# First norm chunk by chunk and four PSUM banks for the first group's items in a Mamba-2 layer with an int4-style FFN

## The chip, the cores and the metric

The kernel runs as one program on the 8 cores of one Trainium2 chip. Each core computes 128 of the 1024 output tokens and shares nothing with the others. The metric is the device time of the slowest core in microseconds (us). The 491.35 us before are the median of 3 runs (486.96 to 493.68).

PE is TensorE, PEld its weight loads, DVE VectorE, ACT ScalarE, POOL GpSimd, SP SyncE, whose queue issues all the transfers here. Each engine works through its own list of instructions in order.

## The reference, cut to what matters

```python
# x: (2, 512, 512); H = 128 heads of 64, G = 8 groups of 16 heads, state 128, chunks of 128 tokens
h = x * rsqrt(mean(x*x) + EPS) * norm_w                   # the first norm
proj = h @ in_proj_w.T                                    # gate | hid, B, C | dt
hBC = silu(causal_conv(hBC, conv_w, conv_b))              # 4 taps
dt = softplus(dt + dt_bias); A_full = -exp(A_log) * dt
A_cs = cumsum(A_full)                                     # within chunks
M = (C B^T) * exp(segsum(A_full))                         # scores, then M @ (hid*dt)
y = M @ (hid*dt) + C @ state * exp(A_cs) + Dp * hid
y = rmsnorm_by_group(y * silu(gate)) * gnorm_w
x = layernorm(x + x + y @ out_proj_w.T)
x = layernorm(x + (silu(x @ Wg) * (x @ Wu)) @ Wd)         # Wg, Wu, Wd dequantized from int32
```

## The kernel before, in words

A core gets a window of 512 tokens: its own chunk of 128 is the last (c = 3), the three before it feed the state. The work runs in three stages: the first norm with the dt steps, eight groups, the FFN. Every product of two float32 operands is made as three bf16 products (`three`, L439): ACT writes the high part of an operand, POOL or DVE the rest.

**Weights.** SP loads units of 128x1024 float32 (512 KB) into a ring of five slots (`load_unit`, L312; a slot is free once ACT and POOL have split its former unit). ACT's `split_unit` (L905) makes the high part, POOL's (L1826) the low one. Units 0 to 3 are split before the loop. Of group 0, unit 0 holds h0 and h1, unit 1 h2 and h3, unit 2 h4 and h5, unit 3 B and C, units 4 and 6 g0, unit 5 h6 and h7, units 7 and 8 g1; units 9, 10 and 11 are group 1's h0 to h5 (`UNITS`, L60).

**First norm.** x arrives in four chunks. ACT squares and sums each (L1044). DVE doubles the own chunk for the residual (L1535), then makes the mean squares of all four chunks at once (L1537), POOL raises all four to the power -0.5 (L1891), DVE scales the four chunks (L1541). PE transposes into `banks[0]` to `banks[3]`, k outside and c inside (L647 to L651), so that bank 0 is whole once its fourth transpose, of chunk 3, is done. ACT and DVE make hT from the banks (L1054, L1545). ACT splits units 0 and 1 before it makes hT, units 2 and 3 behind it.

**dt steps.** PE multiplies hT with w_dt (48 matmuls of 128 columns, L657 to L662) into bank 6, DVE adds the bias (L1554), ACT makes softplus (L1071 to L1073), DVE the steps (L1560, L1561) and later the log decays in three bf16 parts (`log_decays`, L1563). From these PE makes sums over tokens (`cumsums`, L628).

**Items.** A group has twelve: h0, h1, h2, h3, B, C, h4, h5, g0, h6, h7, g1 (`ITEMS`). For each PE makes twelve matmuls (`item`, L449) into one of two banks, `bP[n % 2]`, that is `banks[0]` and `banks[1]` in turn (`item_bank`, L229). It waits first for whoever reads the item before the last, of the same bank: DVE's convolution (`conv`, L1324, three instructions that read the bank) or ACT's silu of a gate (`silu_gate`, L955). ACT starts each convolution with the first tap (`tap`, L913). `banks[2]` and `banks[3]` hold tokens transposed back (`hid_tokens`, L538) and y; the first to use them for group 0 are hid_tokens(0, 0) and (0, 1), behind item h7.

**Order.** The loops over s write each engine's list by hand and overlap three groups: items of group s, states and scores of s - 1, output projection of s - 2. In PE's list `cumsums` stands between h3 and B of group 0, `b_channels` between h5 and g0. SP stores the exponents' parts to DRAM (L405) behind the load that waits for the split of unit 11, and loads them back spread over heads (L364); PE's decay_logs(0, 0) waits for that.

Of the kernel before, what the change touches and what calls it, by code (L numbers as in the profile page):

```python
# [37 lines left out]
NC = len(CONV)  # L38
UNITS_IN = [("h0", "h1"), ("h2", "h3"), ("B", "C"), ("h4", "h5"), ("g0", 0), ("g0", 1), ("h6", "h7"), ("g1", 0), ("g1", 1)]
# [84 lines left out]
def program(nc, ctx, x, w_in, w_dt, convp, gnorm, norm_w, dt_bias, a_log, d_skip, past_mask, w_out,  # L124
# [104 lines left out]
    def item_bank(n):  # L229
        return bP[n % 2], n - 2  # L230
# [64 lines left out]
    with nc.Block() as block:  # L295

        @block.sync
        def _(sp):
# [68 lines left out]
            for c in range(CH):  # L367
                sp.dma_start(xt[:, c, :], x[c * P:(c + 1) * P, :]).then_inc(ld_x[c], 16)
            sp.dma_start(nw[:, :], norm_w).then_inc(S["ld_par"], 16)
            sp.dma_start(wdt_f, w_dt).then_inc(S["ld_wdt"], 16)  # L370
            load_unit(0)
            load_unit(1)
            sp.dma_start(cparam[:, :, :, :].rearrange("p g a b -> p (g a b)"), convp).then_inc(S["ld_par"], 16)
            sp.dma_start(dbias[:, :], dt_bias.broadcast_to([P, H])).then_inc(S["ld_bc"], 16)
            sp.dma_start(alog[:, :], a_log.broadcast_to([P, H])).then_inc(S["ld_bc"], 16)
            sp.dma_start(dsk[:, :], d_skip.broadcast_to([P, H])).then_inc(S["ld_bc"], 16)
            sp.dma_start(pmask[:, :], past_mask).then_inc(S["ld_bc"], 16)
            sp.dma_start(gn[:, :], gnorm).then_inc(S["ld_bc"], 16)
            for n in range(2, RW):
                load_unit(n)  # L380
            for n in range(RW, AHEAD + RW):
                load_unit(n)
# [55 lines left out]
        def _(pe):  # L438
# [10 lines left out]
            def item(g, i):  # L449
# [197 lines left out]
            for k in range(KD):  # L647
                for c in range(CH):
# [4 lines left out]
            pe.wait_ge(S["act_wdt"], 1)  # L653
            pe.wait_ge(S["pool_wdt"], 1)
            pe.wait_ge(S["act_h"], KD)
            pe.wait_ge(S["dve_h"], KD)
            for c in range(CH):  # L657
# [4 lines left out]
            mm.then_inc(S["pe_dt"], 1)  # L662
# [94 lines left out]
            for s in range(0, G - 1):  # L757
# [10 lines left out]
                if s == 0:  # L768
                    cumsums()
# [19 lines left out]
                if s == 0:  # L789
                    b_channels()  # L790
# [113 lines left out]
        def _(act):  # L904
# [137 lines left out]
            for c in range(CH):  # L1042
# [4 lines left out]
            act.wait_ge(S["ld_wdt"], 16)  # L1047
            act.activation(wdt_b[:, 0:KD * H], wdt_f, ACT.Copy).then_inc(S["act_wdt"], 1)
            for n in range(2):
                split_unit(n)  # L1050
            act.wait_ge(S["ld_par"], 32)
            for k in range(KD):
                act.wait_ge(S["pe_xt"], k + 1)
                act.activation(hT[:, 0, k, :], banks[k][:, :], ACT.Copy, scale=nw[:, k:k + 1]).then_inc(S["act_h"], 1)  # L1054
            for n in range(2, AHEAD):
                split_unit(n)
# [7 lines left out]

            act.wait_ge(S["ld_bc"], 16 * 5)
            act.activation(ealog, alog[:, :], ACT.Exp).then_inc(S["act_el"], 1)
# [60 lines left out]
            for s in range(-2, G - 1):  # L1127
# [6 lines left out]
                if s == 0:  # L1134
                    log_dt()
                hi("p", p, 4)
                hi("p", p, 6)
                if s == -2:
                    softplus()
# [12 lines left out]
                if s == 0:  # L1152
                    weights()
# [169 lines left out]
        def _(dve):  # L1323
# [210 lines left out]
            dve.wait_ge(ld_x[PAST], 16)  # L1534
            dve.tensor_scalar(acc[:, :], xt[:, PAST, :], 2.0, None, ALU.mult).then_inc(S["dve_acc0"], 1)  # L1535
            dve.wait_ge(S["act_sq0"], CH)
            dve.tensor_scalar(ms0[:, :], ms0[:, :], 1.0 / D, EPS, ALU.mult, ALU.add).then_inc(S["dve_ms0"], 1)  # L1537
            dve.wait_ge(S["pool_rs0"], 1)
            dve.wait_ge(S["dve_acc0"], 1)
            for c in range(CH):  # L1540
                dve.tensor_scalar(xt[:, c, :], xt[:, c, :], rs0[:, c:c + 1], None, ALU.mult).then_inc(S["dve_xn"], 1)  # L1541
            dve.wait_ge(S["ld_par"], 32)
            for k in range(KD):
# [7 lines left out]
            def dt_bias_added():  # L1551
                dve.wait_ge(S["pe_dt"], 1)
# [51 lines left out]
            dt_bias_added()  # L1604
# [46 lines left out]
            for s in range(-1, G - 1):  # L1651
# [4 lines left out]
                if s == 0:  # L1656
                    log_decays()
# [7 lines left out]
                if s == -1:  # L1665
                    steps_positive()
# [10 lines left out]
                if s == 0:  # L1677
                    state_weights()
# [11 lines left out]
                if s == 0:  # L1690
                    exponents_a()
# [13 lines left out]
                if s == 0:  # L1705
                    exponents_b()
                    mv_copied()
# [117 lines left out]
        def _(pool):  # L1825
# [29 lines left out]
            def group_rstd(g):  # L1855
                if not 0 <= g < G:
# [23 lines left out]
                               pattern=[[0, HG], [1, P]], channel_multiplier=-2).then_inc(S["pool_const"], 1)  # L1880

# [7 lines left out]
            pool.wait_ge(S["pool_const"], 3)  # L1889
            pool.wait_ge(S["dve_ms0"], 1)  # L1890
            pool.tensor_tensor(rs0[:, :], ms0[:, :], mhalf[:, :], ALU.pow).then_inc(S["pool_rs0"], 1)  # L1891
            pool.wait_ge(S["act_wdt"], 1)
            pool.tensor_tensor(wdt_b[:, KD * H:2 * KD * H], wdt_f, wdt_b[:, 0:KD * H], ALU.subtract).then_inc(S["pool_wdt"], 1)
            for n in range(4):
                split_unit(n)
            pool.affine_select(out=mask[:, :], in_=mask[:, :], compare_op=ALU.is_ge, fill=0.0, base=0,
                               pattern=[[1, P]], channel_multiplier=-1).then_inc(S["pool_tri"], 1)
            pool.wait_ge(S["pool_tri"], 1)
            pool.tensor_copy(upto[:, :], mask[:, :]).then_inc(S["pool_tri"], 1)
            pool.tensor_tensor(after[:, :], onesb[:, :], mask[:, :], ALU.subtract).then_inc(S["pool_tri"], 1)  # L1900
            pool.wait_ge(S["pool_ident"], 1)
            pool.tensor_copy(identb[:, :], ident[:, :]).then_inc(S["pool_tri"], 1)
            for n in range(4, AHEAD):
                split_unit(n)
# [12 lines left out]
            pick_heads(0)  # L1917
            pick_heads(1)
            pick_heads(2)
# [8 lines left out]
            for s in range(-1, G - 2):  # L1928
# [186 lines left out]
```

## Time and profile before

| | |
|---|---|
| median of 3 runs | 491.35 us (486.96 to 493.68) |
| profiled execution | 488.76 us; longest span 486.9 us (core 4) |
| spans of cores 0 to 7 | 477.8, 480.3, 483.9, 479.4, 486.9, 480.7, 485.8, 481.2 us |
| busy on core 4 | PE 438.5 us (90%), DVE 396.0 (81%), ACT 379.7 (78%), POOL 373.6 (77%), weight loads 241.7 (50%) |
| chain that ended last | PE 49%, DVE 16%, ACT 10%, POOL 7%, issue 7%, DMA 7%, SP's queue 3% |
| DMA | 71.33 MB, mean 146 GB/s |

A timeline row gives start, duration, engine, line, operation, what is written from what, how many instructions are merged in it, and in brackets how long the engine had been idle and who released it. Clock is the granted TensorE clock as a share of 2.4 GHz.

### The profile page before, as it was taken

Reading aid. Unit: us, or ns where it says so; the run is one execution under the profiler, and the core shown is the slowest. Engines: PE = TensorE matmul, PEld = TensorE weight load, DVE = VectorE, ACT = ScalarE, POOL = GpSimd, SP = SyncE. Lnnn points to the kernel's source line nnn. Section 1 sums busy time; section 2 is a strip of 40 time slices with the busy share of each in tenths; the row PEclk is TensorE's granted clock in tenths of the full one; section 3 lists DMA queues with packets and bytes.
Section 4 is the critical chain, followed back from the end, with each engine's and each line's share of the span. In section 5 each row is a group of like instructions: output and inputs, shape, how many; then the busy total and the mean of one; then the engine's idle time right before and its main releaser. Section 6 shows DMA issues by size and latency. Waiting matters only on the chain.

```text
span 486.9 us, 8595 instructions; the slowest of 8 cores (477.8 to 486.9 us)
## 1 busy us (share of the span) xinstructions
PE 438.5 (90%) x2867; PEld 241.7 (50%) x2914; DVE 396.0 (81%) x639; ACT 379.7 (78%) x610; POOL 373.6 (77%) x245
## 2 busy tenths in 40 slices
PE   0877897999899979999899999999999998969985
PEld 0633444455445544555445545554565554528662
DVE  3385686897999789989997968797888779985794
ACT  4664895897999599789968999799899889726331
POOL 5691682899599949996889699969989999964150
PEclk9988998999999989999989999999999999997999
DMA  7832373249352925283526453725535454244210
GB/s 212 239 102 103 101 227 92 88 133 272 95 176 93 295 89 174 89 293 96 175 88 226 139 174 128 227 92 175 194 114 172 135 174 122 85 161 160 85 45 22
DMA packets 24379, 71.33 MB, mean 146 GB/s; under 512 B 6147, under 2 KB 6957, under 8 KB 24336
## 3 DMA queue, kind: packets, MB, share of 16 engines
q1 hardware_dynamic: 24336, 70.78, 45.7%
q8 instruction: 24, 0.39, 0.3%
q14 instruction: 19, 0.16, 0.1%
HBM read 70.09 MB, written 0.67 MB: 145 GB/s over the span
## 4 chain that ended last, share of the span: by engine, by line
PE 49%; DVE 16%; ACT 10%; POOL 7%; issue 7%; DMA 7%; SPq 3%; POOLq 0%; ACTq 0%; DVEq 0%
PE bank L442 14%; PE bank L443 14%; PE bank L441 14%; DMA wst<-w_in 6%; DVE hid L1339 5%; POOL wr L1829 5%; PE bank L546 3%; ACT yhl L1028 2%; DVE yhl L1467 1%; ACT hid L936 1%; ACT wr L911 1%; DVE fst L1489 1%; PE bank L678 1%; POOL mh L1836 1%; DVE x2f L1386 1%
## 5 line engine op out<-in xcount | busy, mean ns | idle before, releaser
L1829 POOL TENSOR_TENSOR wr<-wst,wr 128x1024 bf16<-128x1024 f32 x104 | 223.9, 2170 | 23.4 <-ACT wr L911 23.4
L1339 DVE SCALAR_TENSOR_TENSOR hid<-bank,cparam,hid 128x511 f32<-128x511 f32 (+2 forms) x192 | 142.9, 746 | 32.2 <-ACT hid L936 27.6
L441 PE MATMUL bank<-hT,wr 128*128 128x512 bf16 (+1 forms) x310 | 113.2, 369 | 8.2 <-DVE hid L1339 5.5
L911 ACT ACTIVATE wr<-wst 128x1024 bf16<-128x1024 f32 x104 | 108.1, 1053 | 11.2 <-DMA wst<-w_in 8.4
L443 PE MATMUL bank<-hT,wr 128*128 128x512 bf16 (+1 forms) x318 | 115.7, 368 | 0.3
L442 PE MATMUL bank<-hT,wr 128*128 128x512 bf16 (+1 forms) x314 | 114.6, 369 | 0.5
L1845 POOL TENSOR_TENSOR x<-x2f,x 128x512 bf16<-128x512 f32 x48 | 55.6, 1159 | 39.9 <-ACT x L1009 39.8
L936 ACT ACTIVATE hid<-bank,cparam 128x512 f32<-128x512 f32 x64 | 49.6, 776 | 22.7 <-PE bank L443 22.4
L441 PEld LDWEIGHTS bank<-hT,wr 128*128 128x128 bf16 x320 | 31.8, 99 | 41.9 <-DVE hid L1339 8.1
L443 PEld LDWEIGHTS bank<-hT,wr 128*128 128x128 bf16 x320 | 31.7, 99 | 35.1 <-issue 1.9
L442 PEld LDWEIGHTS bank<-hT,wr 128*128 128x128 bf16 x320 | 31.7, 99 | 31.5 <-issue 1.6
L1836 POOL TENSOR_TENSOR mh<-mf,mh 128x512 bf16<-128x512 f32 x32 | 40.5, 1274 | 2.4 <-ACT mh L997 2.4
L1386 DVE TENSOR_TENSOR x2f<-bank,w_state 128x512 f32<-128x512 f32 x48 | 32.5, 681 | 8.0 <-PE bank L546 4.4
L943 ACT ACTIVATE hid<-hid 128x512 f32<-128x512 f32 x64 | 37.4, 623 | 1.7 <-DVE hid L1339 1.5
L546 PE MATMUL bank<-ident,hid 128*128 128x128 f32 x256 | 37.1, 278 | 1.5 <-DVE x2f L1386 0.6
L546 PEld LDWEIGHTS bank<-ident,hid 128*128 128x128 f32 x256 | 30.8, 144 | 10.2 <-issue 3.7
L1009 ACT ACTIVATE x<-x2f 128x512 bf16<-128x512 f32 x48 | 30.1, 628 | 0.7 <-DVE x2f L1386 0.7
L441 PE MATMUL bank<-wr,hT 128*128 128x512 bf16 x63 | 24.6, 390 | 4.2 <-DVE hid L1339 4.2
L443 PE MATMUL bank<-wr,hT 128*128 128x512 bf16 x64 | 24.9, 389 | 0.3
L443 PE MATMUL bank<-wr,yhl 128*128 128x512 bf16 x64 | 24.3, 379 | 0.2
L442 PE MATMUL bank<-wr,yhl 128*128 128x512 bf16 x61 | 23.1, 379 | 0.6 <-issue 0.3
L441 PE MATMUL bank<-wr,yhl 128*128 128x512 bf16 x57 | 21.6, 379 | 2.0 <-DVE yhl L1467 2.0
(275 smaller groups left out, 939.0 us busy)
## 6 DMA issues: line engine op xcount, KB each, us to landing
wst<-w_in SPq DMA_DIRECT2D x72, 512.0 KB, 4.2
wst<-w_out SPq DMA_DIRECT2D x32, 512.0 KB, 3.7
fst<-wgu SPq DMA_DIRECT2D x8, 512.0 KB, 5.8
wst<-wgu SPq DMA_DIRECT2D x6, 512.0 KB, 4.0
fw<-sgu SPq DMA_DIRECT2D x4, 512.0 KB, 8.0
wst<-wdn SPq DMA_DIRECT2D x4, 512.0 KB, 3.9
fst<-wdn SPq DMA_DIRECT2D x3, 512.0 KB, 4.5
hid<-x SPq DMA_DIRECT2D x4, 256.0 KB, 3.7
```

The costliest lines, as they stand in the source:

```text
L441: pe.matmul(out_ap, a_hi, b_hi, start=first, stop=False)
L442: pe.matmul(out_ap, a_hi, b_lo, start=False, stop=False)
L443: return pe.matmul(out_ap, a_lo, b_hi, start=False, stop=last)
L546: mm = pe.transpose(token_bank("t", t)[:, i * P:(i + 1) * P], hid[:, g % 2, half * NB // 2 + i, c * P:(c + 1) * P], ident[:, :])
L911: act.activation(wr[:, 0, n % RS, :], wst[:, r % RW, :], ACT.Copy).then_inc(S["act_Wh"], 1)
L936: act.activation(o, src, ACT.Identity, bias=cparam[:, g, i, 4:5], scale=cparam[:, g, i, 3:4]).then_inc(S["act_tap"], 1)
L943: act.activation(o, o, ACT.Silu).then_inc(S["act_hs"], 1)
L1339: dve.scalar_tensor_tensor(out=o, in0=src, scalar=cparam[:, g, i, 3 - d:4 - d], in1=o, op0=ALU.mult, op1=ALU.add).then_inc(S["dve_tap"] if ...
L1386: dve.tensor_tensor(heads(x2f[:, i % 2, :]), heads(token_bank("t", t)[:, :]), half_heads(wst8[:, c, :], g, half), ALU.mult).then_inc(S["dv ...
L1829: pool.tensor_tensor(wr[:, 1, n % RS, :], wst[:, RAW_AT["unit", n] % RW, :], wr[:, 0, n % RS, :], ALU.subtract).then_inc(S["pool_Wl"], 1)
L1836: pool.tensor_tensor(mh[:, 1, qs, :].rearrange("p h i -> p (h i)"), mf[:, q % 2, :], mh[:, 0, qs, :].rearrange("p h i -> p (h i)"), ALU.su ...
L1845: pool.tensor_tensor(x2[:, 1, c, hs], x2f[:, i % 2, :], x2[:, 0, c, hs], ALU.subtract).then_inc(S["pool_X2l"], 1)
```

## The change

The lists of the engines that the loops wrote for the steps before s = 2 (POOL: before s = 1) are written out call by call, in the same order. What differs is below; SP issues the same transfers in the same order.

First norm: ACT waits for its square of chunk c - 2 only. DVE makes a mean square and POOL a power for each chunk, and DVE's list interleaves them with the doubling and the scalings. PE transposes with c outside and k inside, and signals each bank at chunk 3. The four parts of the steps signal one by one, and DVE waits for all four. POOL's powers stand ahead of w_dt's low part and the splits, as the one power did.

Group 0: its items use four banks by `FIRST_BANKS`. item waits, for group 0, until hT is done, and the first users of the token banks wait for the convolution of h5.

```diff
+FIRST_BANKS = [0, 1, 2, 3, 0, 1, 2, 3, 0, 1, 0, 1]
     def item_bank(n):
-        return bP[n % 2], n - 2
+        if n >= NI:
+            return bP[n % 2], n - 2
+        before = [m for m in range(n) if FIRST_BANKS[m] == FIRST_BANKS[n]]
+        return banks[FIRST_BANKS[n]], before[-1] if before else -1
...
 # PE, in item()
+                if g == 0:
+                    pe.wait_ge(S["act_h"], KD)
+                    pe.wait_ge(S["dve_h"], KD)
 # PE, in bank_ready()
                 if before is None:
+                    pe.wait_ge(S["dve_conv"], conv_done(0, "h5"))
                     return
...
-            for k in range(KD):
-                for c in range(CH):
-                    pe.wait_ge(S["dve_xn"], c + 1)
+            def x_channels(c):
+                pe.wait_ge(S["dve_xn"], c + 1)
+                for k in range(KD):
                     mm = pe.transpose(banks[k][:, c * P:(c + 1) * P], xt[:, c, k * P:(k + 1) * P], ident[:, :])
-                mm.then_inc(S["pe_xt"], 1)
+                    if c == CH - 1:
+                        mm.then_inc(S["pe_xt"], 1)
...
 # ACT
+            def square_x(c):
                 act.wait_ge(ld_x[c], 16)
+                if c >= 2:
+                    act.wait_ge(S["act_sq0"], c - 1)
                 act.activation(gate[:, 0, (c % 2) * D:(c % 2 + 1) * D], xt[:, c, :], ACT.Square, accum_out=ms0[:, c:c + 1]
                                ).then_inc(S["act_sq0"], 1)
-                act.wait_ge(S["act_sq0"], c + 1)
...
 # DVE
+            def mean_square_x(c):
+                dve.wait_ge(S["act_sq0"], c + 1)
+                dve.tensor_scalar(ms0[:, c:c + 1], ms0[:, c:c + 1], 1.0 / D, EPS, ALU.mult, ALU.add).then_inc(S["dve_ms0"], 1)
+
+            def x_normed(c):
+                dve.wait_ge(S["pool_rs0"], c + 1)
+                if c == PAST:
+                    dve.wait_ge(S["dve_acc0"], 1)
                 dve.tensor_scalar(xt[:, c, :], xt[:, c, :], rs0[:, c:c + 1], None, ALU.mult).then_inc(S["dve_xn"], 1)
...
             def dt_bias_added():
-                dve.wait_ge(S["pe_dt"], 1)
+                dve.wait_ge(S["pe_dt"], CH)
...
+            mean_square_x(0)
+            mean_square_x(1)
+            own_doubled()
+            x_normed(0)
+            mean_square_x(2)
+            x_normed(1)
+            mean_square_x(3)
+            x_normed(2)
+            x_normed(3)
+            h_lo(0)
...
 # POOL
-            pool.wait_ge(S["dve_ms0"], 1)
-            pool.tensor_tensor(rs0[:, :], ms0[:, :], mhalf[:, :], ALU.pow).then_inc(S["pool_rs0"], 1)
+            def x_rstd(c):
+                pool.wait_ge(S["pool_fill"], 2)
+                pool.wait_ge(S["dve_ms0"], c + 1)
+                pool.tensor_tensor(rs0[:, c:c + 1], ms0[:, c:c + 1], mhalf[:, 0:1], ALU.pow).then_inc(S["pool_rs0"], 1)
...
+            def triangle():
+                pool.wait_ge(S["dve_fill"], 4)
```

## Rows read from the trace of the kernel before

**Rows 1.** Cores: span from first to last instruction, mean granted TensorE clock.

```profile
core 4: 486.9 us, clock 0.975
core 6: 485.8 us, clock 0.985
```

**Rows 2.** Timeline (start, us, engine, what); core 0 twice, then core 5 twice.

```profile
193.63 0.74 DVE L1480 SCALAR_TENSOR_TENSOR acc<-bank,rs,acc 128x512 f32<-128x512 f32 x1
...
333.91 0.74 DVE L1480 SCALAR_TENSOR_TENSOR acc<-bank,rs,acc 128x512 f32<-128x512 f32 x1
...
195.95 0.74 DVE L1480 SCALAR_TENSOR_TENSOR acc<-bank,rs,acc 128x512 f32<-128x512 f32 x1
...
336.25 0.74 DVE L1480 SCALAR_TENSOR_TENSOR acc<-bank,rs,acc 128x512 f32<-128x512 f32 x1
```

**Rows 3.** Timeline of core 4, first norm; in brackets idle before and releaser.

```profile
7.85 0.43 DVE L1535 TENSOR_SCALAR acc<-hid 128x512 f32<-128x512 f32 x1 [5.42 <-DMA hid<-x]
8.99 1.03 POOL L1891 TENSOR_TENSOR rs<-ms,mhalf 128x4 f32<-128x4 f32 x1 [2.64 <-DVE ms L1537]
10.05 2.58 DVE L1541 TENSOR_SCALAR hid<-hid,rs 128x512 f32<-128x512 f32 x4 [1.21 <-POOL rs L1891]
...
12.68 1.06 ACT L911 ACTIVATE wr<-wst 128x1024 bf16<-128x1024 f32 x1 [0.23 <-DMA wst<-w_in]
12.68 3.00 PE L650 MATMUL bank<-ident,hid 128*128 128x128 f32 x13 [0.82 <-DVE hid L1541]
13.64 2.76 ACT L1054 ACTIVATE hT<-bank,nw 128x512 bf16<-128x512 f32 x4
...
17.34 0.22 PE L441 MATMUL bank<-mh,hT 128*128 128x128 bf16 x1 [1.66 <-DVE hT L1545]
```

**Rows 4.** Core 6: the scalings (ns min/median/max); ACT's timeline at hT.

```profile
L1541 DVE TENSOR_SCALAR hid<-hid,rs x4: 474/1854/2341, 10.7 to 16.5; 128x512 f32<-128x512 f32 x4
...
17.63 1.48 ACT L1054 ACTIVATE hT<-bank,nw 128x512 bf16<-128x512 f32 x2 [3.77 <-PE bank L650]
```

**Rows 5.** Windows (length, busy of each engine, clock, DMA): steps, core 4, then core 0.

```profile
17.30:20.20 2.90, 2.84 (x48) 2.81 (x50) 0.00 (x0) 0.64 (x1) 0.00 (x0) 1.00 1.00 325
...
17.50:22.60 5.10, 4.98 (x49) 4.96 (x50) 0.00 (x0) 1.93 (x3) 4.35 (x3) 1.00 0.91 294
```

**Rows 6.** Timeline of core 4, ACT: split of unit 3, first softplus step, tap h4.

```profile
20.86 1.06 ACT L911 ACTIVATE wr<-wst 128x1024 bf16<-128x1024 f32 x1 [0.24 <-DMA wst<-w_in]
...
22.02 0.58 ACT L1071 ACTIVATE x2f<-bank 128x512 f32<-128x512 f32 x1
...
47.45 0.78 ACT L936 ACTIVATE hid<-bank,cparam 128x512 f32<-128x512 f32 x1 [3.44 <-PE bank L443]
```

**Rows 7.** Timeline of core 4, DVE: convolutions of h2 and h3, of B.

```profile
34.54 4.61 DVE L1339 SCALAR_TENSOR_TENSOR hid<-bank,cparam,hid 128x511 f32<-128x511 f32 x6
40.76 2.31 DVE L1339 SCALAR_TENSOR_TENSOR btmp<-bank,cparam,btmp 128x511 f32<-128x511 f32 x3 [1.61 <-ACT btmp L936]
```

**Rows 8.** Timeline of core 4, PE: h2, cumsums, h4, exponents of group 0.

```profile
28.94 0.42 PE L441 MATMUL bank<-hT,wr 128*128 128x512 bf16 x1 [3.58 <-DVE hid L1339]
...
35.82 0.33 PE L637 MATMUL bank<-x,after 128*128 128x128 bf16 x3
...
43.13 0.61 PE L441 MATMUL bank<-hT,wr 128*128 128x512 bf16 x1 [2.53 <-DVE btmp L1339]
...
76.76 1.74 PE L522 MATMUL bank<-mv,sbt 128*128 128x512 bf16 x4 [2.35 <-DMA mv<-acs_parts]
```

**Rows 9.** Windows after the wait before h4: core 4, then core 0.

```profile
43.10:46.30 3.20, 3.17 (x8) 1.19 (x9) 1.91 (x7) 0.91 (x1) 2.12 (x1) 0.51 0.01 3
...
44.30:47.50 3.20, 3.20 (x15) 1.45 (x16) 1.84 (x7) 1.27 (x2) 2.13 (x1) 1.00 0.01 3
```

**Rows 10.** Windows, core 4: tap B to tap h7; units 7 to 11 on POOL.

```profile
39.95:59.67 19.72, 15.72 (x74) 6.95 (x73) 11.45 (x23) 14.18 (x20) 8.70 (x5) 0.91 0.24 76
52.90:67.70 14.80, 13.86 (x69) 6.61 (x69) 10.92 (x21) 12.42 (x20) 13.27 (x8) 1.00 0.67 197
```

More of the change, by code:

```diff
@@ L755, in x1_sums @@
                 mm.then_inc(S["pe_xg"], 1)
-            for s in range(0, G - 1):
+            x_channels(0)
+            x_channels(1)
+            x_channels(2)
+            x_channels(3)
+            steps(0)
+            steps(1)
+            steps(2)
+            steps(3)
+            item(0, 0)
+            item(0, 1)
+            item(0, 2)
+            item(0, 3)
+            cumsums()
+            item(0, 4)
+            item(0, 5)
+            item(0, 6)
+            item(0, 7)
+            b_channels()
+            item(0, 8)
+            item(0, 9)
+            item(0, 10)
+            hid_tokens(0, 0)
+            hid_tokens(0, 1)
+            item(0, 11)
+            item(1, 0)
+            item(1, 1)
+            scores(0)
+            hid_tokens(0, 2)
+            item(1, 2)
+            item(1, 3)
+            decay_logs(0, 0)
+            decay_logs(0, 1)
+            decay_logs(0, 2)
+            decay_logs(0, 3)
+            hid_tokens(0, 4)
+            item(1, 4)
+            hid_tokens(0, 5)
+            item(1, 5)
+            hid_tokens(0, 6)
+            states(0, 0)
+            item(1, 6)
+            item(1, 7)
+            hid_tokens(0, 3)
+            hid_tokens(0, 7)
+            y_from_state(0, 0)
+            item(1, 8)
+            item(1, 9)
+            item(1, 10)
+            y_diag(0, 0)
+            states(0, 1)
+            hid_tokens(1, 0)
+            hid_tokens(1, 1)
+            item(1, 11)
+            y_diag(0, 1)
+            for s in range(2, G - 1):
                 p, g, o = s, s - 1, s - 2
@@ new lines, in _ @@
+            hi("p", 0, 0)
+            hi("p", 0, 1)
+            hi("p", 0, 3)
+            tap(0, "h0")
+            hi("p", 0, 2)
+            tap(0, "h1")
+            log_dt()
+            hi("p", 0, 4)
+            hi("p", 0, 6)
+            silu(0, "h0")
+            tap(0, "h2")
+            tap(0, "h3")
+            tap(0, "B")
+            tap(0, "C")
+            weights()
+            hi("p", 0, 5)
+            tap(0, "h4")
+            silu(0, "h1")
+            silu(0, "h2")
+            silu(0, "h3")
@@ new lines, in _ @@
+            hi("p", 1, 2)
+            x2_hi(0, 1)
+            tap(1, "h1")
+            hi("p", 1, 4)
+            hi("p", 1, 6)
+            silu(1, "h0")
+            tap(1, "h2")
+            b_tokens(0)
+            x2_hi(0, 2)
+            tap(1, "h3")
+            decays(0, 0)
+            decays(0, 1)
+            decays(0, 2)
+            decays(0, 3)
+            tap(1, "B")
+            x2_hi(0, 3)
+            tap(1, "C")
+            m_hi(0, 0)
+            state_hi(0, 0)
+            x2_hi(0, 4)
@@ new lines, in _ @@
+            hi("p", 1, 5)
+            m_hi(0, 1)
+            tap(1, "h4")
+            silu(1, "h1")
+            silu(1, "h2")
+            silu(1, "h3")
+            tap(1, "h5")
+            hi("p", 1, 8)
+            ffn_hi(0)
+            own_hi(0, 0)
+            hi("p", 1, 7)
+            x2_hi(0, 5)
+            silu_gate(1, 0)
+            own_hi(0, 1)
+            m_hi(0, 2)
+            m_hi(0, 3)
+            hi("p", 2, 0)
+            tap(1, "h6")
+            silu(1, "B")
+            hi("p", 2, 1)
@@ L1128, in _ @@
+            silu(1, "C")
+            tap(1, "h7")
+            silu(1, "h4")
+            silu(1, "h5")
+            hi("o", 0, 1)
+            silu(1, "h6")
+            split_bc(1)
+            state_hi(0, 1)
+            silu(1, "h7")
+            x2_hi(1, 0)
+            silu_gate(1, 1)
+            hi("p", 2, 3)
+            for s in range(2, G - 1):
                 p, g, o = s, s - 1, s - 2
@@ L1896, in _ @@
[L1896 to L1902, printed above, removed]
```

272 lines of the change are left out of this document (198 added, 74 removed).

## The prediction, made before the change was run

> **What bounds the kernel now.** I read the spans of the cores first. The time is that of the slowest core, and in the profiled execution that is core 4 with core 6 close behind, 486.9 and 485.8 us [rows 1]; around the longest span lie 1.9 us more (488.76 us in all). The median of the three runs shown, 491.35 us, is 2.6 us above this execution. All sums below are made against 488.76 and then moved.
>
> Then the stretch behind the change. The add of a group's output into acc (L1480) starts on core 0 at 193.63 and at 333.91 us, on core 5 at 195.95 and at 336.25 us [rows 2]: 140.28 and 140.30 us. A core that is 2.3 us late at group 2 is 2.3 us late at group 5, so the loop neither catches up nor loses, and what the first 77 us gain or lose reaches the end whole.
>
> Then the first norm. On core 4 the last chunk of x lands at 7.85 us, POOL's one power takes 1.03 us, and the four scalings on DVE take 2.58 us. But hT's high parts start at 13.64 us with no idle before them, since ACT has just split unit 1, which it could only do when the unit landed (12.68 us, a DMA wait) [rows 3]. So on core 4 the norm is hidden behind a transfer. On core 6 it is not: a scaling that takes 0.47 us there at best takes 2.34 us at worst, the four span 6.29 us, and ACT stands 3.77 us waiting for the transposes before it starts hT at 17.63 us [rows 4]. Those long scalings run while POOL works on w_dt and the units.
>
> Then the first group. On core 4 ACT splits unit 3 after a DMA wait (20.86 us) and starts softplus at 22.02 us, call it A [rows 6]. DVE goes from there without a gap: two convolutions, the log decays, which are done when the convolution of h2 starts at 34.54 us (A + 12.5), and h2 and h3 until 39.15 us (A + 17.1) [rows 7]. The convolution of B starts at 40.76 us, call it S (A + 18.74). PE waits for the banks: 3.58 us before h2, 2.53 us before h4 [rows 8]. After S, ACT is the longest queue: from tap B to the start of tap h7, 19.72 us, it works 14.18 us and waits 5.54 us, 3.44 of it for h4 [rows 6, 10].
>
> **The change, part by part.** *Norm.* DVE's queue has own_doubled, which waits for chunk 3 (7.85 us), ahead of the first scaling, so nothing of it is "chunk by chunk" until x is whole. From there: doubling to 8.3, scalings 0 and 1 to 9.5, and chunk 3 behind its power. Four powers of one column replace one of four; no row of this one shows such a single column at this place, so I bound each between nothing and the 1.03 us of [rows 3]: the last scaling ends between 9.8 and 11.7 us instead of 12.6, its four transposes (13 took 3.00 us) 0.9 us later, all before ACT is free at 13.74 us. Core 4 gains 0 here. On core 6 ACT is free from unit 1 at 13.86 us (17.63 less 3.77), so hT starts there 3.8 us earlier [rows 4]. That POOL's long subtractions no longer meet DVE's scalings is the reason; w_dt_lo and the splits are behind the four powers in POOL's order and wait for nothing new.
>
> The Trainium skill, "SBUF — State Buffer", section "SBUF: two separate sides", says that GpSimd and VectorE take turns on a shared port pair as an exclusive lock held for the whole instruction; by that rule the 2.34 us scaling has waited for a whole subtraction, which the trace agrees with.
>
> *Steps.* The 48 small matmuls of dt take 2.9 us on core 4, where the transposes end 1.66 us before them, and 49 matmuls take 5.0 us on core 0, though both rows show clock 1.00 [rows 3, 5]. The new transposes end near 12 us but hT is ready at 17.3 us as before, so on core 4 PE stands idle 5 us and I expect the slow spacing there: plus 2 us for the steps, of which ACT's wait for unit 3 covers 0.9. A moves 1.1 us back on core 4. The bounds are 0 and 1.1.
>
> *Banks 2 and 3 for h2 and h3.* PE no longer waits 3.58 us; at 15 matmuls in 3.2 us [rows 9] the 48 of h0 to h3 take 10.2 us from the end of the steps and are done by A + 9.5. That buys nothing for their convolutions: DVE is full until A + 17.1. But cumsums stands between h3 and B in PE's order and waits for the log decays at A + 12.5. Now it starts there, not behind h3 at 35.82 us (A + 13.8). From its start to tap B (39.95 us) were 4.13 us, from tap B to the convolution 0.81 [rows 7, 8, 10]: S' = A + 17.5 instead of A + 18.74, a gain of 1.2 us.
>
> *A new idle stretch.* In exchange PE waits 3 to 4 us in one piece before cumsums. After the wait of 2.53 us before h4, core 4 shows clock 0.51 (1.2 GHz nearly throughout) and starts 8 matmuls in 3.2 us, core 0 after the same wait clock 1.00 and starts 15 [rows 9]: 7 matmuls of 0.21 us, 1.5 us, and I take 1.7 for cumsums and B with their small matmuls. I expect the halved clock on the core that ends last, since the new wait is longer than one that has already done it: S' is 1.7 us later. The bounds are 0 and 1.7.
>
> The Trainium skill, "TensorE: Matmul & The Clock Gate", section "HAM oscillation — how this bites in real kernels", warns that idle stretches between bursts drop the clock to half; by that rule the sum is 3.3 us gained on core 4 rather than 5.0.
>
> *B, C, h4 to h7 in four banks.* C, h4, h5, g0 and h6 follow B on PE back to back, since their banks were left by the convolutions of h1, h2, h3, B and C. Only h7 waits, for g0's silu. So ACT runs through: its 14.18 us of work take 14.2, not 19.72, and tap h7 starts 5.5 us earlier against S. POOL starts unit 7 when ACT has split it, 3.4 us earlier (the wait for h4 is gone), and of the 14.80 us to the end of unit 11 only 13.27 are work [rows 10]: 3.4 + 1.5 = 4.9 us. Unit 11 is what SP waits for before it stores the exponent parts, and PE waits for those until 76.76 us [rows 8]: this chain is the later one, so 4.9 us count. Units 7 to 11 are asked for by SP as ring slots empty, and those empty earlier too; I cost the loads at nothing, covered by ACT's and POOL's queues, and at up to 3 us if one lands late.
>
> *Edits at nothing.* The wait of item() for hT was already made by the steps; the wait of hid_tokens for the convolution of h5 is behind h7 in PE's list, and h7 waits for g0's silu, which ACT makes after tap h5; the act_sq0 waits that go end at x's own DMA wait; the triangle's wait is met. SP issues the same transfers in the same order.
>
> **Sum on core 4:** +1.1 - 1.2 + 1.7 - 4.9 = -3.3 us, so 485.5 us for this execution; without the halved clock -5.0. Core 6, whose steps are slow already: -3.8 - 1.2 + 1.7 - 4.9 = -8.2. Which core is last changes between executions, so I take a gain of 5.3 us, between the two and nearer core 4: 491.35 - 5.3 = **486.0 us**.
>
> **Rivals.**
> *The norm was the bound (0.18).* If the last core is usually one like core 6, held by the long scalings, the full 8.2 to 9.9 us come: 481 to 483 us. For it: core 6 is only 1.1 us behind core 4 [rows 1]. Against it: core 4, with the norm hidden, is still last.
> *The early time is given back (0.16).* ACT's splits wait for units that land when they land [rows 3, 6], and own_doubled keeps the norm from starting before x is whole, so the norm does not do what it says; if units 7 to 11 also land no earlier, 3 of the 4.9 us go: 489 to 491 us. Against it: the ring is freed by compute in this stretch.
> *Slower (0.05).* PE's order is fixed, so banks filled early only gather its idle time into one stretch before cumsums. Each halved stretch costs 1.7 us, steps 1.1. It decides where four or more fall on the last core's path that did not before (cumsums, h4, after h7, the exponents' wait): 1.1 + 4 x 1.7 = 7.9 against a gain of 6.1: 493 us.
> The forecast itself has 0.61, its own range 483.5 to 488.5.
>
> **Numbers.** The range takes the forecast's bounds, the upper part of the first rival and most of the second: 481.5 to 490.5 us. Two per cent (9.8 us, about what a measurement of this kernel tells from no change) is 481.5 us: faster 0.15, within 0.81, slower 0.04.
>
> **What would show it.** In the changed profile, on core 4-like cores: hT's start unmoved, behind unit 1's DMA wait; scalings at 0.5 us each; hT 3.8 us earlier on cores like 6; one PE wait of 3 to 4 us before cumsums and clock about 0.5 behind it; PE without idle from B to h6; ACT without idle from tap B to tap h7; SP's first exponent store about 4 us earlier; the same 140.3 us between the two adds into acc. I am wrong if units 7 to 11 land late, if clock drops come in later groups, or if a core's last place has another cause.

## The result, and the profile after

The changed kernel took **486.77 us** (median of 20 runs), the kernel before in the same session 490.52 us. The ratio is 0.9936 (95% interval 0.9906 to 0.9965), 3.1 us less: a gain clear of noise, but no change by the bound of 2%. Ratios leave out the executions in which the cores of a die ran at a lower clock and took longer, so they differ a little from those of the medians. In a later session the same pair gave 0.9954 (0.9926 to 0.9981). The forecast was 486.0 us with a range of 481.5 to 490.5. The profiled execution of the changed kernel took 487.83 us, 1.9 us of them around its longest span. Spans and clocks, to be read against [rows 1]:

```profile
core 2: 477.0 us, clock 0.984
...
core 4: 485.9 us, clock 0.974
...
core 6: 478.6 us, clock 0.964
core 7: 483.1 us, clock 0.962
```

Core 4 is again last, by 2.8 us, while core 6, which was almost last, has gained 7.2 us.

**The first norm.** Timeline of core 4 after; it answers to [rows 3] (L1725 doubles, L1735 scales, L681 transposes, L996 splits, L1142 makes hT):

```profile
8.00 0.43 DVE L1725 TENSOR_SCALAR acc<-hid 128x512 f32<-128x512 f32 x1 [2.34 <-DMA hid<-x]
8.35 0.48 DVE L1735 TENSOR_SCALAR hid<-hid,rs 128x512 f32<-128x512 f32 x1
...
9.72 1.89 DVE L1735 TENSOR_SCALAR hid<-hid,rs 128x512 f32<-128x512 f32 x2 [0.38 <-POOL rs L2143]
...
12.31 1.06 ACT L996 ACTIVATE wr<-wst 128x1024 bf16<-128x1024 f32 x1 [0.20 <-DMA wst<-w_in]
13.28 2.40 ACT L1142 ACTIVATE hT<-bank,nw 128x512 bf16<-128x512 f32 x4
...
16.92 0.27 PE L467 MATMUL bank<-mh,hT 128*128 128x128 bf16 x1 [4.14 <-DVE hT L1741]
```

hT follows the split of unit 1 without a gap. Two scalings took 1.89 us here, where two of 0.48 us were expected. On core 6 it now starts at 13.85 us, where it stood at 17.63 us [rows 4], 3.8 us earlier as forecast.

**The first group.** Windows of PE (length, busy and matmuls, clock, DMA share, GB/s), the steps and the sums on core 4, then sums and B on core 0:

```profile
16.90:22.00 5.10, 5.08 (x52) 1.00 0.91 276
...
37.00:40.20 3.20, 3.17 (x26) 0.50 0.55 180
...
36.50:40.70 4.20, 4.09 (x39) 1.00 0.57 194
```

PE's waits on core 4 between 20 and 80 us (total, times, longest), and ACT's timeline at taps B and h7:

```profile
PE bank L551 <- DMA mv<-acs_parts: 5.5, 1, 5.5
PE bank L667 <- DVE x L1769: 5.3, 1, 5.3
```

```profile
42.96 0.78 ACT L1021 ACTIVATE btmp<-bank,cparam 128x512 f32<-128x512 f32 x1 [8.46 <-PE bank L469]
...
56.88 0.77 ACT L1021 ACTIVATE hid<-bank,cparam 128x512 f32<-128x512 f32 x1
```

The many waits for banks are gone. Two are left: before the sums (L667), with clock 0.50 (1.2 GHz) behind it, and before the decay logs (L551). Between the taps lie 13.92 us instead of the 19.72 us of [rows 10], and ACT has no idle time there.

**Where it was given back.** SP's timeline on core 0 before: the 1 MB load of the first FFN unit (its first half), the first and the last of the six stores of the exponents (32 KB each), the first load back. Then PE's decay logs, and DVE's next work:

```profile
59.28 0.42 SPq L330 DMA_DIRECT2D fst<-wgu  x1
...
67.96 0.38 SPq L405 DMA_DIRECT2D acs_parts<-hh  x1
...
70.30 0.43 SPq L406 DMA_DIRECT2D b_parts<-hh  x1
...
72.01 1.26 SPq L364 DMA_DIRECT2D sbt<-b_parts  x3
...
75.21 1.04 PE L522 MATMUL bank<-mv,sbt 128*128 128x512 bf16 x4 [1.18 <-DMA mv<-acs_parts]
76.72 0.69 DVE L1386 TENSOR_TENSOR x2f<-bank,w_state 128x512 f32<-128x512 f32 x1 [2.12 <-PE bank L546]
```

The same on core 0 after:

```profile
56.88 0.43 SPq L335 DMA_DIRECT2D fst<-wgu  x1
...
64.19 0.38 SPq L431 DMA_DIRECT2D acs_parts<-hh  x1
...
66.76 0.43 SPq L432 DMA_DIRECT2D b_parts<-hh  x1
...
70.64 1.26 SPq L369 DMA_DIRECT2D sbt<-b_parts  x3
...
73.77 1.89 PE L551 MATMUL bank<-mv,sbt 128*128 128x512 bf16 x4 [4.09 <-DMA mv<-acs_parts]
...
76.55 0.69 DVE L1575 TENSOR_TENSOR x2f<-bank,w_state 128x512 f32<-128x512 f32 x1 [6.29 <-PE bank L576]
```

The stores go 3.77 us earlier. From the last store to the first load were 1.71 us and are 3.88 us. The 1 MB load went out 8.68 us ahead of the first store and goes out 7.31 us ahead of it now, so the stores follow it more closely. So the decay logs start only 1.44 us earlier, the four of them take 1.89 us instead of 1.04, and DVE goes on 0.17 us earlier. Window 73 to 77 us on core 0 (busy of each engine, clock, DMA share, GB/s), before and after:

```profile
73.00:77.00 4.00, 2.82 (x16) 1.46 (x15) 1.81 (x4) 3.38 (x5) 1.16 (x1) 1.00 0.57 189
```

```profile
73.00:77.00 4.00, 3.23 (x11) 1.82 (x12) 0.45 (x1) 2.05 (x4) 0.00 (x0) 0.57 0.40 139
```

The table has the means over the eight cores of one profiled execution of each kernel, in us: the first store, last store to first load, the first decay log, the first gated half of group 0 on DVE (g0), and from there to the end of the span. It takes in the experiments below.

| kernel | first store | store to load | decay log | g0 | g0 to end | ratio of times (95%) |
|---|---|---|---|---|---|---|
| before | 69.9 | 2.6 | 78.1 | 110.5 | 371.5 | 1 |
| changed | 65.5 | 4.3 | 75.7 | 108.8 | 371.9 | 0.9936 (0.9906 to 0.9965) |
| changed, again | 65.5 | 4.5 | 76.0 | 109.2 | 371.2 | 0.9954 (0.9926 to 0.9981) |
| norm alone | 68.3 | 3.0 | 77.1 | 109.7 | 370.9 | 1.0002 (0.9971 to 1.0033) |
| banks alone | 67.5 | 3.8 | 77.2 | 110.3 | 370.9 | 0.9963 (0.9933 to 0.9992) |
| ffn load late | 66.0 | 2.1 | 73.9 | 106.0 | 370.7 | 0.9907 (0.9873 to 0.9941) |
| stores first | 61.3 | 6.2 | 73.8 | 106.6 | 371.1 | 0.9925 (0.9893 to 0.9957) |
| both of these | 61.5 | 3.8 | 72.1 | 103.8 | 371.2 | 0.9841 (0.9799 to 0.9883) |
| tokens ahead | 65.8 | 4.7 | 76.6 | 105.3 | 372.0 | 0.9883 (0.9854 to 0.9913) |
| B ahead | 61.8 | 3.8 | 71.5 | 104.5 | 370.6 | 0.9874 (0.9841 to 0.9906) |
| PE kept busy | 64.9 | 3.9 | 74.8 | 106.5 | 372.1 | 0.9875 (0.9833 to 0.9916) |

The change moves the first store by 4.4 us and g0 by 1.7 us. What reaches g0 reaches the end in the mean: the column behind it stays within 1.5 us. On single cores it runs from 368.1 to 377.3 us, which decides who is last. Each row but its ratio is one execution, and the two of the changed kernel differ by 0.4 us at g0: in these executions the mean span is only 1.4 us shorter than before (482.0 and 480.6 us), where the ratio over all executions gives 3.1.

### The profile page after: what moved, and what is told of

The parts are those of the page before. It is cut to its first block, busy times and chain, and to the rows that moved or that the text cites. A ratio compares the mean times of both kernels' runs of the same rounds, so it can differ in the third digit from the quotient of the medians.

```text
span 485.9 us, 8663 instructions; the slowest of 8 cores (477.0 to 485.9 us)
## 1 busy us (share of the span) xinstructions
PE 439.9 (91%) x2914; PEld 242.4 (50%) x2914; DVE 397.1 (82%) x642; ACT 379.1 (78%) x610; POOL 375.1 (77%) x248
## 4 chain that ended last, share of the span: by engine, by line
PE 47%; DVE 16%; POOL 10%; ACT 9%; DMA 8%; issue 7%; SPq 3%; POOLq 0%; ACTq 0%; DVEq 0%
PE bank L467 14%; PE bank L468 13%; PE bank L469 13%; DMA wst<-w_in 6%; POOL wr L2079 6%; DVE hid L1528 5%; PE bank L576 3%; ACT wr L996 2%; DVE yhl L1656 1%; ACT yhl L1113 1%; DVE fst L1678 1%; PE bank L712 1%; ACT hid L1021 1%; POOL mh L2086 1%; DVE x2f L1575 1%
## 5 line engine op out<-in xcount | busy, mean ns | idle before, releaser
L996 ACT ACTIVATE wr<-wst 128x1024 bf16<-128x1024 f32 x104 | 108.0, 1052 | 13.3 <-DMA wst<-w_in 13.2
L467 PE MATMUL bank<-hT,wr 128*128 128x512 bf16 (+1 forms) x320 | 116.8, 369 | 1.3 <-DVE hid L1528 1.3
L468 PE MATMUL bank<-hT,wr 128*128 128x512 bf16 (+1 forms) x320 | 116.5, 368 | 0.0
L469 PE MATMUL bank<-hT,wr 128*128 128x512 bf16 (+1 forms) x320 | 115.9, 366 | 0.0
L2095 POOL TENSOR_TENSOR x<-x2f,x 128x512 bf16<-128x512 f32 x48 | 55.7, 1161 | 42.2 <-ACT x L1094 42.1
L1021 ACT ACTIVATE hid<-bank,cparam 128x512 f32<-128x512 f32 x64 | 49.4, 776 | 13.3 <-PE bank L469 13.0
L467 PEld LDWEIGHTS bank<-hT,wr 128*128 128x128 bf16 x320 | 31.7, 99 | 34.6 <-DVE hid L1528 3.0
L467 PE MATMUL bank<-wr,hT 128*128 128x512 bf16 x64 | 24.8, 387 | 4.0 <-DVE hid L1528 3.6
L467 PE MATMUL bank<-wr,yhl 128*128 128x512 bf16 x64 | 24.2, 379 | 2.1 <-DVE yhl L1656 2.0
L469 PE MATMUL bank<-wr,hT 128*128 128x512 bf16 x64 | 24.8, 387 | 0.0
L468 PE MATMUL bank<-wr,hT 128*128 128x512 bf16 x64 | 24.8, 387 | 0.0
L469 PE MATMUL bank<-wr,yhl 128*128 128x512 bf16 x64 | 24.2, 379 | 0.0
```

The source lines that it names most:

```text
L467: pe.matmul(out_ap, a_hi, b_hi, start=first, stop=False)
L468: pe.matmul(out_ap, a_hi, b_lo, start=False, stop=False)
L469: return pe.matmul(out_ap, a_lo, b_hi, start=False, stop=last)
L996: act.activation(wr[:, 0, n % RS, :], wst[:, r % RW, :], ACT.Copy).then_inc(S["act_Wh"], 1)
L1021: act.activation(o, src, ACT.Identity, bias=cparam[:, g, i, 4:5], scale=cparam[:, g, i, 3:4]).then_inc(S["act_tap"], 1)
L2095: pool.tensor_tensor(x2[:, 1, c, hs], x2f[:, i % 2, :], x2[:, 0, c, hs], ALU.subtract).then_inc(S["pool_X2l"], 1)
```

## The experiments

Ratios are to the kernel before, run on the same chip in the same session. All edits but that of "banks alone" are made to the changed kernel.

### Halves of the change

One kernel keeps the new norm and goes back to two banks (and to PE's old waits for them), the other keeps the old norm and takes four:

```diff
 def item_bank(n):            # norm alone
+    return bP[n % 2], n - 2
-    ...
-    return banks[FIRST_BANKS[n]], before[-1] if before else -1
```

> The changed kernel with its first group's items back in two banks; the chunk-by-chunk norm stays. My theory: the norm only pays where POOL met DVE's scalings (core 6, 3.8 us), elsewhere hT stands behind unit 1's landing; the slowest core of an execution is mostly another, so the ratio to the kernel before is 0.996 to 1.000 (0 to 2 us), and the first store of the exponents moves only with hT. Rival (the norm is where the 3.1 us came from): ratio 0.992 to 0.995, as the whole change.

> The kernel before with the first group's items in four banks and its old norm. My theory: the chain to the exponents' first store gets 3 to 5 us shorter on every core, and most of it is given back in their way through DRAM; ratio 0.994 to 0.999 (0.5 to 3 us). The trace should show the wait of the decay logs longer than before on cores whose norm was short. Rival (the banks bring all of the 3.1 us): 0.992 to 0.995. Rival (the banks bring nothing): 0.999 to 1.003 and an unmoved first store.

The norm alone gives 1.0002, the banks alone 0.9963. hT starts at 14.9 us in the mean of the cores in the kernel before (up to 17.6) and at 16.1 us (up to 18.2) with the banks alone, two executions of the same old norm; with the new one it starts at 13.3 to 13.7. Banks alone, the wait of the decay logs is the longer one, up to 6.1 us (core 1). Both first theories hold within the intervals. One detail of the second missed: the first store came 2.4 us earlier in the mean, not 3 to 5 us on every core, since hT was 1.2 us late in that execution (counted from hT it is 3.6 us). Together the halves do a little more than the banks alone, and the intervals are too wide to price the rest.

```diff
-own_doubled()
 x_normed(0)
 ...
 x_normed(2)
+own_doubled()
 x_normed(3)
```

> The changed kernel with DVE's doubling of the last chunk of x behind the scalings of the first three, so that the norm is chunk by chunk in fact. Theory, hT's high parts stand behind ACT's split of unit 1 whatever the norm does: the first scaling starts at 5 to 6 us instead of 8.0 to 9.2, the last scaling ends within 0.7 us of where it did, hT starts where it did (13.6 to 15.3 us), ratio 0.992 to 0.995, as the changed kernel. Rival, the norm was still late on some cores: 0.988 to 0.991.

Measured 0.9925 (0.9893 to 0.9958), inside the theory's range, with an interval that reaches into the rival's. hT starts at 12.6 to 13.7 us, in the changed kernel at 12.6 to 15.3. Timeline of core 0, with POOL's work ahead of the powers:

```profile
4.33 2.01 POOL L2129 TENSOR_SCALAR_AFFINE_SELECT mv<-mv 64x2048 bf16<-64x2048 bf16 x1
6.43 1.11 POOL L2143 TENSOR_TENSOR rs<-ms,mhalf 128x1 f32<-128x1 f32 x2
...
7.01 0.49 DVE L1735 TENSOR_SCALAR hid<-hid,rs 128x512 f32<-128x512 f32 x1 [1.79 <-POOL rs L2143]
```

The first scaling starts at 7.01 us, not at 5 to 6: POOL builds masks until 6.3 us, so there is a second thing in the norm's way. hT gained at most the scatter of executions (0.5 us in the mean), as it stands right behind ACT's split of unit 1 on six of the eight cores (cores 5 and 6 wait 0.25 and 0.74 us more, for another load).

### The exponents' way through DRAM

Two things stand in SP's queue ahead of the stores. One is load_ffn(0), the 1 MB load (with its scales). The other is the load of a unit that must wait for its ring slot; what is behind it on SP waits too.

```diff
 # ffn load late
-if (kind, b) == ("p", 0) and 0 <= a - 1 < ON_RING[0]:
+if (kind, b) == ("p", 0) and 1 <= a - 1 < ON_RING[0]:
     load_ffn(a - 1)
 ...
     load_exponents(1)
+    load_ffn(0)
 # stores first
-if AHEAD + RW <= n < NU:
-    load_unit(n)
 if (kind, a, b) == ("p", 1, 3):
     ...                      # the six stores
+if AHEAD + RW <= n < NU:
+    load_unit(n)
```

The kernel with both edits ran first:

> The changed kernel with SP's queue alone reordered: the load of the first dequantised unit (1 MB with its scales) goes behind both groups' exponents, and the six stores of the exponents stand ahead of the load of the next unit. Theory 1, the time was given back because the stores and loads of the exponents queue behind 512 KB transfers: the last store lands within 2.5 us of its issue, the loads return 2 to 4 us earlier, the decay logs start 3 to 4 us earlier, and the time is 2 to 4 us below the changed kernel's, ratio 0.985 to 0.990. Theory 2, the round trip costs its own latency whatever is in front: decay logs within 1 us of where they are now, ratio 0.992 to 0.995. Theory 3, the late unit costs more than it gives: ratio above 0.995, with ACT waiting for a unit.

> One half of the reordered queue of SP (0.984 with both): only the load of the first dequantised unit (1 MB with its scales) goes behind both groups' exponents; the stores still stand behind the load of the unit that waits for its ring slot. Theory 1, the bytes in front are what the exponents waited for: nearly the whole step, 0.984 to 0.988. Theory 2, the stores waited behind a load that waited for its ring slot (SP issues in order), and the bytes matter little: 0.990 to 0.994, first store within 1 us of the changed kernel's (64.2 to 66.5 us).

> The other half: the six stores of the exponents stand ahead of the load that waits for its ring slot, the 1 MB of the first dequantised unit stays in front of them. Theory 2 (SP's order holds the stores): first store 3 to 5 us earlier than in the changed kernel, decay logs 2 to 4 us earlier, ratio 0.984 to 0.988. Theory 1 (bytes in front): the stores are issued earlier and land no earlier, last store to first load over 5 us, ratio 0.990 to 0.994.

SP's waits on core 4 (48 to 76 us; L311 is the ring's slot, L369 the stores' landing, L427 their data) and PE's decay logs. Changed kernel (to 78 us):

```profile
SPq L311 <- POOL wr L2079: 23.9, 6, 10.1
SPq L369 <- DMA b_parts<-hh: 3.4, 1, 3.4
...
77.49 1.89 PE L551 MATMUL bank<-mv,sbt 128*128 128x512 bf16 x4 [5.55 <-DMA mv<-acs_parts]
```

The ffn load late:

```profile
SPq L369 <- DMA b_parts<-hh: 0.9, 1, 0.9
...
73.75 1.04 PE L552 MATMUL bank<-mv,sbt 128*128 128x512 bf16 x4 [1.84 <-DMA mv<-acs_parts]
```

The stores first:

```profile
SPq L369 <- DMA b_parts<-hh: 4.3, 1, 4.3
SPq L427 <- DVE hh L1785: 1.2, 1, 1.2
...
74.77 1.89 PE L551 MATMUL bank<-mv,sbt 128*128 128x512 bf16 x4 [3.88 <-DMA mv<-acs_parts]
```

Both:

```profile
SPq L427 <- DVE hh L1786: 1.2, 1, 1.2
...
72.10 1.04 PE L552 MATMUL bank<-mv,sbt 128*128 128x512 bf16 x4 [0.69 <-DMA mv<-acs_parts]
```

The ratios of the halves, 0.9907 and 0.9925, fall where each expectation had the theory that its half matters little; the traces say more. With the big load out of the way the wait for the landing falls from 3.4 to 0.9 us. With the stores first and the big load still in front they are issued 4.2 us earlier in the mean, but the way from the last store to the first load takes 6.2 us, and 1.9 us are left at the decay logs. The Trainium skill, "DMA: Bandwidth & Descriptors", section "Queues, rings and completion order", says that each DMA engine works off a ring in its order, which these numbers (2.1, 4.3 and 6.2 us) agree with.

How close the stores follow the big load puts these kernels in order. The 1 MB load is issued 8.7 us ahead of the first store before and with the norm alone, and the first load back comes 2.6 and 3.0 us behind the last store. It is issued 7.3 us ahead in every kernel with four banks that leaves SP's order alone, and it takes 3.8 to 4.7 us. With the stores first it is 3.3 us and 6.2, and 2.1 with the load moved behind. The 1.4 us by which the change brings the stores closer are about the 1.5 us of idle time that the forecast saw leave POOL's stretch [rows 10]; no run sets that apart.

So neither theory has it alone. The landing is set by the big load in front, the issue by the unit load that waits for its slot, and the two add: at g0 the halves give 2.7 and 2.1 us, both together 4.9. In the kernel with both, the stores wait only for their data. Two details of its expectation missed: the ratio, 0.9841, is just under the 0.985 to 0.990, and the first load still came 3.8 us after the last store, though SP does not wait for the landing there. Two unit loads with their slots stand between.

### Work ahead of the decay logs

```diff
+hid_tokens(0, 4)
+item(1, 4)
 decay_logs(0, 0)
 ...
 decay_logs(0, 3)
-hid_tokens(0, 4)
-item(1, 4)
```

> The changed kernel with PE's order alone changed: the transposes of the fifth token block and the item behind them stand ahead of the first group's four decay logs, which wait for the exponents. Theory 1, PE and through it DVE (6.29 us idle on core 0) stand on the exponents' way back, and the idle stretch halves the clock: DVE weights and convolves in the gap, the decay logs run at the full clock, 2 to 3.5 us less than the changed kernel, ratio 0.986 to 0.990. Theory 2, only the clock matters (0.85 us for the four matmuls on core 0): 0.5 to 1.2 us less, ratio 0.990 to 0.993. Theory 3, the loop absorbs it elsewhere: 0.993 to 0.995.

Measured 0.9883. Decay logs on core 0, and DVE on core 4 in the stretch that was idle (7.7 us on that core in the changed kernel):

```profile
76.69 1.04 PE L551 MATMUL bank<-mv,sbt 128*128 128x512 bf16 x4 [2.10 <-DMA mv<-acs_parts]
```

```profile
71.27 0.68 DVE L1575 TENSOR_TENSOR x2f<-bank,w_state 128x512 f32<-128x512 f32 x1
71.87 2.31 DVE L1528 SCALAR_TENSOR_TENSOR hid<-bank,cparam,hid 128x511 f32<-128x511 f32 x3
77.13 1.29 DVE L1551 SCALAR_TENSOR_TENSOR mf<-bank,cbm 128x512 f32<-128x512 f32 x2 [2.95 <-ACT bank L1053]
```

The decay logs start 0.9 us later in the mean than in the changed kernel, and g0 still comes 3.4 us earlier. DVE does 3 us of its work in the gap, and the decay logs take 1.04 us on seven of the eight cores. The first theory held: the engines stood on the exponents' way back.

> Both remedies at once: SP's queue reordered (0.984 alone) and PE's tokens and item ahead of the decay logs (0.988 alone). If both mend the same stall they don't add: 0.982 to 0.986. If they mend two things they add: 0.977 to 0.980. If the decay logs, ready at about 72 us now, are held by the work put ahead of them: 0.986 to 0.990.

This gave 0.9843 (0.981 to 0.9876), the 0.984 of SP's order alone, and g0 at 103.5 us against 103.8: both mend the same stall.

### The sums, and the clock

```diff
+item(0, 4)
 cumsums()
-item(0, 4)
```

> The changed kernel with B's item ahead of the cumulative sums in PE's order, so that the wait before them (3 to 5 us, a halved clock behind it) is shorter by B's 12 matmuls. Theory, that wait and its clock lie on the path to the exponents' stores: B's 2.6 us leave the path, the first store comes 1.5 to 3 us earlier; but the exponents' round trip gives most of it back as it did before: ratio 0.989 to 0.993. Rival, unit 3 (B's) is what PE would wait for and holds the sums: ratio above 0.995. Rival, what comes early before the stores reaches the end whole: 0.987 to 0.989.

My theory missed. At 0.9874 this is the rival that what comes early before the stores reaches the end whole: first store 3.7 us earlier than in the changed kernel, decay logs 4.2, g0 4.3. Unlike the change's own gain it was not given back: the 1 MB load moved with the stores (it is issued 3.7 us earlier too, still 7.3 us ahead of the first one), and the way from the last store to the first load did not get longer (3.8 against 4.3 us). Timeline of ACT on core 4 (taps B and C), and PE at the sums:

```profile
35.65 0.78 ACT L1021 ACTIVATE btmp<-bank,cparam 128x512 f32<-128x512 f32 x1 [1.66 <-PE bank L469]
38.36 0.46 ACT L1021 ACTIVATE ctmp<-bank,cparam 128x128 f32<-128x128 f32 x1 [1.93 <-PE bank L469]
```

```profile
36.10:38.50 2.40, 2.21 (x37) 1.00 0.57 205
```

Tap C came at 43.65 us on this core and comes at 38.36: B's matmuls left the path, and the 18 small matmuls run at clock 1.00 instead of 0.50.

```diff
+def keep_busy():
+    for _ in range(12):
+        pe.matmul(bB[:, :], hT[:, 0, 0, 0:P], hT[:, 0, 1, :], start=True, stop=True)
 ...
+keep_busy()
 cumsums()
 ...
+pe.wait_ge(S["dve_b"], 1)
+keep_busy()
 decay_logs(0, 0)
```

> The changed kernel with twelve matmuls of 128x512 (2.6 us) whose results nobody reads ahead of the cumulative sums, and twelve more ahead of the first group's decay logs; both are in waits of PE (3 to 5 us each), so that nothing waits for them longer than it did, and the idle stretches in front of both become short. It isolates the clock from the wait. Theory, the halved clock behind the waits costs 1 us at the sums with B and 0.85 us at the decay logs: the 18 small matmuls and B run at the full clock, four decay logs in 1.04 us instead of 1.89; ratio 0.989 to 0.992. Rival, the clock costs nothing that counts: 0.993 to 0.995. Rival, cores whose wait is short (under 2.6 us) are held: above 0.995.

Measured 0.9875 (0.9833 to 0.9916), below what the theory gave, though its interval takes that in. Core 4: PE's window at the sums and B, and its decay logs:

```profile
36.50:40.70 4.20, 4.12 (x40) 1.00 0.53 160
```

```profile
76.03 1.04 PE L551 MATMUL bank<-mv,sbt 128*128 128x512 bf16 x4 [3.73 <-DMA mv<-acs_parts]
```

All eight cores show 1.04 us for the four decay logs. On cores 1, 3 and 6 PE still waited 2.1 to 4.3 us for the sums, and the last three matmuls of the sums took 0.51 to 0.53 us as at the halved clock, not 0.33. From the first decay log to g0 the mean is 31.7 us here, 33.1 us in the changed kernel and 32.3 us before, where some cores kept the full clock. So 24 matmuls whose results nobody reads are worth 2.2 us at g0 in this execution, 1.3 of them behind the decay logs.

### The whole, and the last core

> SP's queue reordered (0.984 alone) and B's item ahead of the cumulative sums (0.987 alone), together. They mend two stretches that follow each other: the stores' data earlier, and the stores not held. If each stretch hands its gain on: first store 3 us ahead of the reordered kernel's (58 to 62 us), ratio 0.975 to 0.980. Rival, the exponents are then early enough and ACT or DVE, full from B on, bind: ratio 0.981 to 0.985, decay logs with no wait before them.

Measured **477.28 us**, 0.9767 (0.9729 to 0.9804), against 489.2 us of the kernel before: the best version, at the bound of 2% (its interval reaches across it), and 8.2 us below the changed kernel of the same session. First store at 57.6 us, decay logs at 68.2, g0 at 99.9; the first theory held (decay logs still wait 0.9 to 1.8 us), and each of the two stretches handed on its gain (3.8, 3.9 and 3.9 us against SP's order alone).

> The changed kernel once more, as it is, beside the other three: 0.990 to 0.997. Its trace should again show first stores at 64 to 67 us, decay logs after a wait of 2 to 6 us and 1.89 us for the four of them on most cores, and the last core again one that lost 2 to 4 us between its third and its fifth gated half (163 to 203 us) or late in the first group, not one with a late norm.

It gave 0.9954. Its last core (2) has the second latest g0 (111.27 us) and 41.5 us from the fourth gated half to the fifth, where the other cores have 38.2 to 40.5; the first part of the expectation held, and the either-or on the last core was drawn too sharply, since late g0 and late loss met. The stretch is best read on core 4 of the changed kernel: DVE's fourth and fifth gated half, ACT's waits (163 to 210 us), windows of PE:

```profile
167.44 0.68 DVE L1641 TENSOR_TENSOR yt<-bank,gate 128x512 f32<-128x512 f32 x1
209.91 0.69 DVE L1641 TENSOR_TENSOR yt<-bank,gate 128x512 f32<-128x512 f32 x1
```

```profile
ACT wr L996 <- DMA wst<-w_in: 3.9, 2, 2.3
...
173.00:176.00 3.00, 2.61 (x10) 0.65 0.41 154
176.00:179.00 3.00, 3.00 (x16) 0.78 0.00 0
```

Core 4 needs 42.5 us here, core 5 38.5 with 0.6 us of such waits. Before the change core 4 needed 42.2, with one such wait of 1.6 us. Two units land late in the changed kernel, PE runs dry and then runs at a lower clock: some 4 us that help to make core 4 the last one in both executions and lie behind the first group. In the changed kernel's execution core 4 also has the latest g0 (110.48 us). That the landing is the cause was only read, no run took it away.

## Why the prediction was right, and where it was not

*Norm.* Right: no gain where hT stood behind unit 1, 3.8 us on core 6. The powers of one column took 0.55 to 0.79 us, inside the bounds. The last scaling on core 4 took about 1.4 us, not 0.5, as it ran beside POOL's subtraction for w_dt (10.17 to 11.32 us), and so did those of cores 3 and 7; that scalings no longer meet subtractions thus held for the units alone. Nothing waited for it. The chance of 0.18 for the norm as the bound goes to nothing: alone it gave 1.0002.

*Steps.* Right in kind. 48 matmuls took 4.3 us on core 4 at clock 1.00 (16.92 to 21.18 us) after 4.14 us of idle time, 1.4 us more than in [rows 5]; 2 were forecast. Unit 3 landed later in this execution (ACT splits it at 23.21 us, in [rows 6] at 20.86), so softplus, A, started at 24.37 us on this core, 2.35 us later than before by the transfer and not 1.1 by the steps, which were covered. On cores 0, 5 and 6 they were not: there the split of unit 3 ends 1.3 to 2.0 us before A.

*Sums.* The wait before them came, 2.0 to 5.3 us. Tap B starts at A + 16.8 us on core 0, at the full clock, and at A + 18.6 on core 4, at half: 1.8 us for the halved clock, 1.7 forecast. With the 0.81 us to the convolution, S' = A + 17.6 and A + 19.4 stand against 17.5 and 19.2.

*Banks.* The 4.9 us were right up to the first store. On core 4 it comes 42.1 us behind A instead of 46.3: 4.2 us, of which the halved clock has taken 1.7 and the earlier sums given 1.2, which leaves 4.7.

*The step that failed* is the one behind it: that these 4.9 us count because PE waits for the chain's end, with transfers that cost nothing more (of the round trip through DRAM the forecast had no term), and its ground, that "what the first 77 us gain or lose reaches the end whole". From g0 on that held in the mean. Between the first store and g0 it did not: 2.7 of 4.4 us were lost. Of these, 1.7 are the longer way from the last store to the first load, behind the 1 MB load that now goes out 7.3 us ahead of them and not 8.7, 0.3 the slower issue of the stores, and 0.7 the halved clock from the decay logs on (33.1 us to g0 instead of 32.3, and 31.7 with PE kept busy). I had costed the unit loads at up to 3 us, but never looked at what is queued ahead of the six small stores, nor at the wait in front of the decay logs, where the clock fell as I had forecast it for the sums. (The rule cited for it, of the Trainium skill, "TensorE: Matmul & The Clock Gate", section "HAM oscillation — how this bites in real kernels", that idle stretches between bursts drop the clock to half, agrees with both places: clock 0.50 at the sums on core 4, 1.89 us for the decay logs on seven of eight cores.)

*The sum.* The gain was forecast as 5.3 us and measured as 3.1. On core 4 the terms behind A came out within 0.6 us, but with the later A its first store is 1.9 us earlier only, its g0 0.9 us later than before (110.48 and 109.60), and its span 1.0 us shorter where 3.3 were forecast; core 6 gained 7.2 of 8.2. That the forecast landed 0.8 us from the median is so in part luck. The comparison was to 490.5 us, 0.9 us under the 491.35 of three runs from which it was subtracted, and that offset covers part of the missing gain. Of the rivals, the second (time given back) had its mechanism come in, at the stores instead of at units 7 to 11. The third named the right place for a further halved clock ("the exponents' wait"); one more of them fell on most cores, not enough to turn the sign.

## To carry to other kernels

A gain ahead of a round trip through DRAM has to be followed through the queue: ask which large transfers are now in front of the small ones, and which instruction of the issuing engine waits for a slot ahead of them. A change that brings the small ones closer behind the large one gives part of its gain back; one that moves both alike does not. Here each of the two was worth 2 to 3 us at the point that sets the end. When waits are gathered into one long one, put independent work of the fixed order into it; where there is none, matmuls whose results nobody reads can pay for themselves.

## What the runs showed of the hardware

- The same 32 KB store of exponents, issued last of six, was followed by the first load, which waits for it, 2.1 us later in the mean with no 1 MB load ahead, 2.6 us with that load 8.7 us ahead of the first store, 4.3 with it 7.3 us ahead, and 6.2 with it 3.3 us ahead.
- PE's clock behind the same wait differed: in the changed kernel a wait of 3.46 us (core 2) gave 1.89 us for four decay logs, a wait of 3.73 us behind the twelve added matmuls (core 4) 1.04 us. In 24 profiled waits of the decay logs in the two runs of the changed kernel and the one with the doubling late, 22 showed 1.89 us.
- The halved clock outlasts the four decay logs: they take 0.85 us longer, and from their start to g0 it is 1.3 us (33.1 against 31.7), since the transposes and the next item begin at it too. On core 4 of the changed kernel the clock is 0.50 from 77.4 to 79.5 us, 0.56 to 82.0 and 1.00 behind that.
